# Three edits to a graph-attention and expert kernel: the first projection, the expert weights, the node listing

## The chip, the cores and the metric

The kernel runs on one core of one Trainium2 chip. The metric is the device time of one execution in microseconds (us); smaller is better. The profile is of one such execution.

## The reference

`x` is 6250 nodes by 512 features, `src` and `dst` are 100,000 edges. Everything is float32.

```
xn   = layernorm(x)
fs   = xn @ W_src + b_src; fd = xn @ W_dst + b_dst; fv = xn @ W_val + b_val   # 8 heads of 64
el   = sum over f of fs*attn_l;   er = sum over f of fd*attn_r                # one number per node and head
e    = leaky_relu(el[src] + er[dst])
rst  = segment softmax of e over dst, times fv[src], summed over dst
x1   = x + rst
xn1  = layernorm(x1)
logits = xn1 @ Wr + br;  expert = argmax over 8;  gate = softmax of one number = 1
out  = x1 + relu(xn1 @ W1[expert] + b1[expert]) @ W2[expert] + b2[expert]
```

## The kernel before, in words

Five stages follow one another, each a block of per-engine programs with a barrier behind it. A tile is 128 nodes; there are 49 tiles. SyncE (SP) issues the plain loads and stores of all stages, and each engine works strictly in the order of its program.

**Prepare** (`prepare_phase`). The 16 logit columns of the projection aren't made from full products: `W_src` is multiplied by `attn_l` element by element and summed over the 64 features of each head (8 columns), `W_dst` by `attn_r` likewise. In the kernel before, VectorE multiplies `W_src` (`attend_src`, line 267, four pieces of 128x512) and sums it (`fold(0)`, line 273, four reductions), normalises tile 0 (`normalise(0, 0, 0)`, lines 286 to 293), and then waits for `dst_attended`: POOL multiplies `W_dst` alone, four pieces on line 230. After that VectorE sums `W_dst` (`fold(1)`) and increments `proj_ready`. TensorE transposes tile 0 (line 447), waits for `proj_ready`, and in its first step transposes tile 1 *before* it projects tile 0 (`project`, line 455, 16 matmuls of 128x264); ScalarE copies each transposed tile out of PSUM (line 386). SP loads `W_src`, tile 0 of `x`, `W_dst`, `W_val`, tile 1, in that order. Every later tile repeats: normalise, transpose, project, evacuate.

**Message**. Gathers of node rows by POOL, softmax weights and message products on VectorE, segment sums on TensorE. The diff leaves it alone.

**Update** (`node_update_phase`). Per tile: SP loads the sums (`upd_agg`, 260 KB, line 967) and `x` (`upd_xt`, 256 KB, line 968) five tiles ahead into eight buffers and stores the new row (`x_rows`, 257 KB, line 972) from one of four buffers; ScalarE divides by the denominator (line 1051, eight pieces), takes a root (line 1057) and copies the transposed tile (line 1062); VectorE adds (line 1005), normalises; TensorE transposes and multiplies by the 8 routing columns. VectorE writes a row buffer again only when its store four tiles earlier has landed (`row_out`).

**Route** (`route_phase`). VectorE finds each node's expert and its place in a list sorted by expert. The list itself is made in seven chunks of seven tiles (`C = 7`): for a chunk VectorE makes `here` (line 1209, which tile of the list each node is in), `value[..., 0]` and `value[..., 1]` from it (lines 1211 and 1212), and `place` (line 1216, 128x896, the row within the list's tile); TensorE adds the chunk to the list with seven small matmuls (line 1247). For chunks 4 and 6 (`ON_POOL`) POOL makes `place` in 14 pieces on line 1161. At the end VectorE makes the table of each list tile's expert (lines 1219 to 1223) and, when TensorE's last matmul is done, the node numbers (lines 1225 to 1229). At the start of this stage SP issues the loads of the two biases (1 and 2 MB) and of both weights of all eight experts (16 loads of 512 KB, lines 1153 and 1154).

**Experts** (`ffn_phase`). 56 list tiles: POOL gathers the rows, VectorE normalises, TensorE transposes and multiplies by the two weights of the tile's expert, VectorE adds, POOL scatters. It begins when all weights have landed and the list is known.

## Time and profile before

| | us |
|---|---|
| median of 3 runs (lowest to highest) | 1751.94 (1750.99 to 1752.94) |
| the profiled execution's own time | 1752.64 |
| its span, first to last instruction | 1750.5 |
| busy: PE / DVE / POOL / ACT | 1479.8 / 1282.4 / 964.4 / 531.9 |
| prepare, message | 0 to 233, 233 to 1312 |
| update, route, experts | 1312 to 1459, 1459 to 1492, 1492 to 1750.5 |

PE is TensorE's matmuls, PEld its weight loads, DVE is VectorE, ACT ScalarE, POOL GpSimd, SPq, ACTq and POOLq what these engines' sequencers do, DMA issues above all. In a row of the timeline "x4" means four merged instructions, and the brackets hold how long the engine had been idle and who released it. PEclk is TensorE's granted clock as a share of full speed. The DMA share is the mean time that packets took on the 16 DMA engines, so it may exceed 1 where packets overlap. The shares of busy time are averages over stages with different limits; the stages are read one by one.

### The profile page before, as it was taken

How to read it: one execution, taken by the hardware profiler on the slowest of the kernel's cores; microseconds unless marked ns; L12 is line 12 of the kernel's file. 1: busy time of each engine (PE TensorE's matmuls, PEld its weight loads, DVE VectorE, ACT ScalarE, POOL GpSimd, SP SyncE). 2: the span in 40 equal slices, each digit the busy share in tenths (PEclk: the TensorE clock that was granted, in tenths of full speed). 3: DMA queues.
4: the chain of work that ended last, by engine and by line, in shares of the span. 5: the costliest groups of instructions: out<-in, count | busy, mean ns of one | idle time of the engine just before them, and what ended most of it. 6: DMA issues, size and time to landing. Idle time of an engine off the chain costs nothing. (4 is left out here: it accounts for less than half of the span.)

```text
span 1750.5 us, 40495 instructions
## 1 busy us (share of the span) xinstructions
PE 1479.8 (85%) x8584; PEld 1204.4 (69%) x8585; DVE 1282.4 (73%) x3469; ACT 531.9 (30%) x2033; POOL 964.4 (55%) x1093
## 2 busy tenths in 40 slices
PE   4999939888888888888898888988787994799996
PEld 3888827667676767766677667777666993566664
DVE  5756568878878878877888768888758998455553
ACT  1321112222222222223222323332219991122221
POOL 2300047777777777777777777777730003444442
PEclk9999969999999899999899989999995555899998
DMA  5444458878888888888888888888849987433331
GB/s 190 143 133 133 130 173 236 237 236 243 242 252 242 243 247 248 248 239 269 249 247 254 254 249 259 267 259 254 255 135 302 284 269 270 134 124 120 121 117 41
DMA packets 136685, 374.16 MB, mean 214 GB/s; under 512 B 23344, under 2 KB 27442, under 8 KB 136204
## 3 DMA queue, kind: packets, MB, share of 16 engines
q0 software_dynamic: 75968, 250.03, 48.8%
q1 hardware_dynamic: 52316, 93.79, 16.3%
q10 hardware_dynamic: 8208, 28.58, 4.9%
q14 instruction: 171, 1.40, 0.2%
q8 instruction: 22, 0.36, 0.1%
HBM read 320.29 MB, written 54.70 MB: 214 GB/s over the span
## 5 line engine op out<-in xcount | busy, mean ns | idle before, releaser
L584 POOL DMA_INDIRECT msg_rows<-node_table,msg_index x832 | 794.2, 955 | 237.8 <-issue 225.9
L855 PE MATMUL msg_ps_sum<-msg_message,msg_hot 128*128 128x260 f32 x3328 | 841.9, 408 | 28.8 <-DVE msg_message L643 23.6
L855 PEld LDWEIGHTS msg_ps_sum<-msg_message,msg_hot 128*128 128x128 f32 x3328 | 650.0, 201 | 135.7 <-issue 33.1
L643 DVE TENSOR_TENSOR msg_message<-msg_rows,msg_ps_chain 128x2048 f32<-128x2048 f32 x208 | 473.4, 2276 | 0.0
L757 ACT COPY msg_stage<-logit 128x48 bf16 x832 | 190.6, 231 | 175.0 <-issue 102.9
L840 PEld LDWEIGHTS msg_ps_chain<-msg_stage,msg_hotT 128*128 128x128 bf16 x2496 | 87.1, 96 | 174.5 <-issue 138.1
L840 PE MATMUL msg_ps_chain<-msg_stage,msg_hotT 128*128 128x16 bf16 x2496 | 93.5, 170 | 124.3 <-ACT msg_stage L757 116.0
L625 DVE TENSOR_SCALAR msg_hot<-lane,step_dst 128x128 f32<-128x128 f32 x832 | 187.3, 297 | 0.0
L455 PE MATMUL prp_ps_v<-proj,prp_xT 128*128 128x264 f32 x784 | 184.6, 389 | 0.0
L763 ACT ACTIVATE msg_ps_chain<-msg_z 128x32 f32<-128x32 f32 x208 | 41.8, 201 | 447.3 <-DVE msg_z L637 327.2
L455 PEld LDWEIGHTS prp_ps_v<-proj,prp_xT 128*128 128x128 f32 x784 | 146.7, 192 | 23.1
L634 DVE TENSOR_TENSOR msg_z<-msg_rows,msg_ps_chain 128x32 f32<-128x32 f32 x208 | 38.2, 183 | 121.4 <-issue 89.7
L1289 POOL DMA_INDIRECT out<-ffn_yo,nodes x56 | 56.7, 1013 | 119.4 <-DVE ffn_yo L1317 119.4
L1161 POOL TENSOR_SCALAR rou_place<-lane,rou_row_of 128x128 bf16<-128x128 f32 x14 | 15.6, 1133 | 183.9 <-DVE rou_row_of L1204 183.9
L1379 PE MATMUL ffn_ps_h<-w,ffn_xT 128*128 x448 | 108.2, 385 | 4.0 <-ACT ffn_xT L1349 3.4
L1394 PE MATMUL ffn_ps_y<-w,ffn_hT 128*128 x224 | 105.4, 593 | 0.6 <-ACT ffn_hT L1354 0.6
L1051 ACT ACTIVATE upd_rst<-upd_agg,upd_den 128x64 f32<-128x64 f32 x392 | 98.8, 337 | 8.8 <-DVE upd_den L998 8.8
L1316 DVE TENSOR_TENSOR ffn_yo<-ffn_ps_y,b2b 128x512 f32<-128x512 f32 x56 | 38.7, 692 | 74.4 <-PE ffn_ps_y L1394 74.4
L1379 PEld LDWEIGHTS ffn_ps_h<-w,ffn_xT 128*128 128x128 f32 x448 | 81.8, 193 | 14.6 <-issue 5.4
L1094 PEld LDWEIGHTS upd_ps_r<-upd_wr,upd_xT 128*128 128x128 f32 x392 | 89.5, 333 | 0.0
L575 POOL MEMSET msg_junk<- 1x9 f32 x1 | 0.1, 98 | 157.8 <-POOLq L125 157.8
L1094 PE MATMUL upd_ps_r<-upd_wr,upd_xT 128*128 128x8 f32 x392 | 83.9, 344 | 0.0
(188 smaller groups left out, 1310.9 us busy)
## 6 DMA issues: line engine op xcount, KB each, us to landing
msg_dst_wide<-dst_rows ACTq DMA_DIRECT2D x52, 512.0 KB
msg_rows<-node_table,msg_index POOLq DMA_INDIRECT x832, 3.9
node_table<-prp_row SPq DMA_DIRECT2D x49, 260.0 KB, 2.1
sums<-msg_out SPq DMA_DIRECT2D x49, 260.0 KB, 4.1
upd_agg<-sums SPq DMA_DIRECT2D x49, 260.0 KB, 3.7
x_rows<-upd_row SPq DMA_DIRECT2D x49, 257.0 KB, 3.9
prp_xt<-in_x SPq DMA_DIRECT2D x48, 256.0 KB, 2.8
upd_xt<-in_x SPq DMA_DIRECT2D x48, 256.0 KB, 4.5
```

The source lines that it names most:

```text
L455: ins = pe.matmul(ps_v[s][:, half, 0:PROJ // 2], xT[:, s, k * P:(k + 1) * P], w.proj[:, k, half * (PROJ // 2):(half + 1) * (PROJ // 2)], s ...
L584: pool.indirect_dma_start(out=rows[:, r, j], out_offset=None, in_=table, in_offset=bass.IndirectOffsetOnAxis(ap=index[:, r, j:j + 1], axis ...
L625: ins = dve.tensor_scalar(hot[:, q, j], c.lane[:, :], c.step_dst[:, bass.ds(g * G + j, 1)], None, ALU.is_equal)
L643: dve.tensor_tensor(message[:, b, :, 0:D].rearrange("p g (h f) -> p g h f", h=H), rows[:, q, :, 0:D].rearrange("p g (h f) -> p g h f", h=H ...
L757: ins = act.copy(stage[:, b, j].rearrange("p a l -> p (a l)"), c.logit3[:, bass.ds(at, 6 * H)])
L840: ins = pe.matmul(ps_er[e][:, j], hotT[:, e, j], stage[:, b, j, part], start=part == 0, stop=part == 2)
L855: ins = pe.matmul(ps_sum[:, half * BANK:][:, bass.ds(at, SUM // 2)], hot[:, q, j], message[:, q % 2, j, half * (SUM // 2):(half + 1) * (SU ...
L1051: ins = act.activation(rst[:, s, h * HD:(h + 1) * HD], agg[:, r, h * HD:(h + 1) * HD], ACT.Identity, scale=den[:, s, h:h + 1])
L1094: ins = pe.matmul(ps_r[s][:, :], xT[:, s, k * P:(k + 1) * P], wr[:, k], start=k == 0, stop=k == KC - 1)
L1289: pool.indirect_dma_start(out=y, out_offset=bass.IndirectOffsetOnAxis(ap=c.nodes[:, t:t + 1], axis=0), in_=yo[:, t % 2], in_offset=None, b ...
L1379: ins = pe.matmul(ps_h[:, s], xT[:, s, k * P:(k + 1) * P], f.w1[:, k, bass.ds(e * HID, HID)], start=k == 0, stop=k == KC - 1)
L1394: ins = pe.matmul(ps_y[s][:, :], hT[:, s, k * P:(k + 1) * P], f.w2[:, k, bass.ds(e * D, D)], start=k == 0, stop=k == HC - 1)
```

## The change

**Prepare.** `W_dst` is loaded ahead of tile 0 of `x`. VectorE now waits for `W_dst` as well and multiplies and sums its first two pieces; POOL multiplies the other two. Then VectorE normalises tile 0, sums POOL's two pieces, and increments `proj_ready`. TensorE projects tile 0 straight behind its own transposes, and tile 1 is transposed after that.

**Update.** The expert weights' buffers are taken before this stage. In each of its first six passes of eight tiles SP loads one expert's first weight (third tile of the pass) and second weight (seventh tile). The route stage loads the biases and experts 6 and 7.

**Route.** `here` gets a buffer for every chunk. ScalarE makes `value[..., 0]` of all seven chunks, and `place` of chunks 4 and 6 as relu(1 - (lane - row)^2): seven 128x128 squares and one 128x896 relu each. POOL has chunk 5 alone, VectorE chunks 0 to 3. TensorE waits for ScalarE's counters too.

```diff
@@ prepare, SP
             sp.dma_start(w.wlog[:, 0], W_src.rearrange("(k p) n -> p k n", p=P)).then_inc(src_w_in, 16)
+            sp.dma_start(w.wlog[:, 1], W_dst.rearrange("(k p) n -> p k n", p=P)).then_inc(dst_w_in, 16)
             load(0, 0)
-            sp.dma_start(w.wlog[:, 1], W_dst.rearrange("(k p) n -> p k n", p=P)).then_inc(dst_w_in, 16)
@@ prepare, POOL
-            for k in range(KC):
+            for k in range(KC // 2, KC):
                 ins = pool.tensor_tensor(w.wlog[:, 1, k], w.wlog[:, 1, k], w.attn[:, 1], ALU.mult)
@@ prepare, VectorE
-            attend_src()
-            fold(0)
+            attend(0, KC)
+            fold(0, 0, KC)
+            dve.wait_ge(attn_in[1], 16)
+            dve.wait_ge(dst_w_in, 16)
+            attend(1, KC // 2)
+            fold(1, 0, KC // 2)
             normalise(0, 0, 0)
             dve.wait_ge(dst_attended, 1)
-            fold(1).then_inc(proj_ready, 1)
+            fold(1, KC // 2, KC).then_inc(proj_ready, 1)
@@ prepare, TensorE
             pe.wait_ge(proj_ready, 1)
+            project(0, 0)
+
             def step(i, r, k):
                 if exists(i + 1):
                     transpose(i + 1, (r + 1) % 2)
-                project(i, r % 2)
+                if not isinstance(i, int) or i > 0:
+                    project(i, r % 2)
@@ update, SP
+            def load_first(e):
+                sp.dma_start(f.w1[:, :, bass.ds(e * HID, HID)], W1[bass.ds(e, 1)].rearrange("o (k p) n -> p (o k) n", p=P)).then_inc(f.loaded, 16)
...
             def step(i, r, k):
                 if exists(i + 5):
                     load(i + 5, (r + 5) % R)
+                if r == 2:
+                    load_first(k)
+                if r == 6:
+                    load_second(k)
                 if not isinstance(i, int) or i > 0:
                     store(i - 1, (r + 3) % 4)
@@ route
-    ON_POOL = (4, 6)
+    ON_POOL, ON_ACT = (5,), (4, 6)
...
-            for e in range(NX):
+            for e in range(NT // 8, NX):
...
+        @block.scalar
+        def _(act):
+            def value_lanes(ch):
+                at = slice(C * ch, C * ch + C)
+                act.wait_ge(here_ready, ch + 1)
+                act.activation(value[:, at, 0], here[:, at], ACT.Identity, scale=lane1[:, 0:1]).then_inc(lanes_valued, 1)
+
+            def place_chunk(ch, n):
+                for j in range(C):
+                    t = C * ch + j
+                    act.activation(square[:, j], c.lane[:, :], ACT.Square, bias=away[:, t:t + 1]).then_inc(squared, 1)
+                act.wait_ge(squared, C * (n + 1))
+                act.activation(place[:, C * ch:C * ch + C], square[:, :, :], ACT.Relu, bias=c.ones[:, 0:1],
+                               scale=-1.0).then_inc(placed_act, 1)
+                act.wait_ge(placed_act, n + 1)
+
+            value_lanes(0)
+            act.wait_ge(away_ready, 1)
+            place_chunk(ON_ACT[0], 0)
+            for ch in range(1, 4):
+                value_lanes(ch)
+            place_chunk(ON_ACT[1], 1)
+            for ch in range(4, NC):
+                value_lanes(ch)
@@ route, VectorE
-                link(dve.tensor_tensor(here[:, :, :], c.count[:, 0:FT].unsqueeze(1).broadcast_to([P, C, FT]),
-                                       tile_of[:, at].unsqueeze(2).broadcast_to([P, C, FT]), ALU.is_equal))
-                dve.tensor_scalar(value[:, at, 0], here[:, :, :], lane1[:, 0:1], None, ALU.mult)
-                link(dve.tensor_tensor(value[:, at, 1], here[:, :, :], first_node[:, at].unsqueeze(2).broadcast_to([P, C, FT]),
-                                       ALU.mult))
-                dve.engine_nop().then_inc(valued, 1)
-                if ch not in ON_POOL:
+                dve.tensor_tensor(here[:, at], c.count[:, 0:FT].unsqueeze(1).broadcast_to([P, C, FT]),
+                                  tile_of[:, at].unsqueeze(2).broadcast_to([P, C, FT]), ALU.is_equal).then_inc(here_ready, 1)
+                if ch == 0:
+                    dve.wait_ge(rows_known, 1)
+                    dve.tensor_scalar(away[:, :], row_of[:, :], -1.0, None, ALU.mult).then_inc(away_ready, 1)
+                dve.wait_ge(here_ready, ch + 1)
+                dve.tensor_tensor(value[:, at, 1], here[:, at], first_node[:, at].unsqueeze(2).broadcast_to([P, C, FT]),
+                                  ALU.mult).then_inc(valued, 1)
+                if ch not in ON_POOL + ON_ACT:
```

The order of the instructions at three places. First TensorE at the start of the prepare stage; `prp_ps_t` takes the transposes (four per tile), `prp_ps_v` the projection (16 matmuls per tile, listed as 8 instructions). Before:

```order
L447 MATMUL prp_ps_t<-ident,prp_xn 128x128 x8
L455 MATMUL prp_ps_v<-proj,prp_xT 128x264 x8
L447 MATMUL prp_ps_t<-ident,prp_xn 128x128 x4
L455 MATMUL prp_ps_v<-proj,prp_xT 128x264 x8
L447 MATMUL prp_ps_t<-ident,prp_xn 128x128 x4
```

Now:

```order
L451 MATMUL prp_ps_t<-ident,prp_xn 128x128 x4
L459 MATMUL prp_ps_v<-proj,prp_xT 128x264 x8
L451 MATMUL prp_ps_t<-ident,prp_xn 128x128 x8
L459 MATMUL prp_ps_v<-proj,prp_xT 128x264 x8
L451 MATMUL prp_ps_t<-ident,prp_xn 128x128 x4
```

The transposes of tile 1 have moved from ahead of the first projection to behind it, where those of tile 2 also stand.

Second VectorE at the same place, as one piece of the difference (L286 to L293 is the normalisation of tile 0):

```order
 L267 TENSOR_TENSOR wlog<-wlog,attn 128x512 x4
 L273 TENSOR_REDUCE proj<-wlog 128x8 x4
-L286 BN_STATS prp_stats<-prp_xt 128x6
-L110 TENSOR_SCALAR junk<-junk 1x1
-L288 BN_AGGR prp_mv<-prp_stats 128x2
-L291 RECIPROCAL prp_rstd<-prp_std 128x1
-L293 TENSOR_SCALAR prp_xn<-prp_xt,prp_mv,prp_rstd 128x512
-L273 TENSOR_REDUCE proj<-wlog 128x8 x4
+L267 TENSOR_TENSOR wlog<-wlog,attn 128x512 x2
+L273 TENSOR_REDUCE proj<-wlog 128x8 x2
+L286 BN_STATS prp_stats<-prp_xt 128x6
```

Two products and two reductions of `W_dst` now stand ahead of tile 0's normalisation; two of the four reductions behind it are gone.

Third SP in the update stage, around its third tile, with the loads `upd_agg` and `upd_xt` and the store `x_rows`. Before:

```order
L972 DMA x_rows<-upd_row 128x514
L967 DMA upd_agg<-sums 128x520
L968 DMA upd_xt<-in_x 128x512
L972 DMA x_rows<-upd_row 128x514
L967 DMA upd_agg<-sums 128x520
```

Now:

```order
L979 DMA x_rows<-upd_row 128x514
L974 DMA upd_agg<-sums 128x520
L975 DMA upd_xt<-in_x 128x512
L982 DMA w<-in_L_ffn_W 128x4x256
L979 DMA x_rows<-upd_row 128x514
L974 DMA upd_agg<-sums 128x520
```

One weight load stands between a tile's loads and the next store, on one tile in four.

## Rows read from the trace of the kernel before

**Rows 1.** Busy time by stretch: prepare, the update's filling, update, route, experts.
```profile
core 0: us, PE busy (x) PEld busy (x) DVE busy (x) ACT busy (x) POOL busy (x), PEclk, DMA share, GB/s
32.00:233.00 201.00, 195.28 (x987) 165.45 (x985) 122.86 (x364) 44.98 (x125) 13.64 (x14) 1.00 0.40 129
...
1315.00:1323.00 8.00, 0.00 (x0) 0.00 (x0) 4.78 (x17) 6.26 (x22) 0.00 (x0) 0.50 1.05 380
1334.00:1440.00 106.00, 100.89 (x464) 97.33 (x463) 98.19 (x349) 103.71 (x386) 0.00 (x0) 0.50 0.95 286
1465.00:1486.00 21.00, 4.08 (x35) 3.00 (x35) 19.78 (x47) 0.00 (x0) 14.15 (x14) 0.50 1.04 370
...
1502.00:1700.00 198.00, 193.41 (x844) 135.67 (x845) 105.67 (x187) 45.48 (x94) 90.42 (x92) 1.00 0.37 119
```

**Rows 2.** Timeline, first 37 us: start, duration, engine, line, operation [idle before <- releaser].
```profile
8.73 2.50 DVE L267 TENSOR_TENSOR wlog<-wlog,attn 128x512 f32<-128x512 f32 x4 [4.02 <-DMA wlog<-in_L_gnn_W_src]
...
11.27 2.47 DVE L273 TENSOR_REDUCE proj<-wlog 128x8 f32<-128x512 f32 x4
...
15.23 0.55 DVE L293 TENSOR_SCALAR prp_xn<-prp_xt,prp_mv,prp_rstd 128x512 f32<-128x512 f32 x1
15.65 4.93 POOL L230 TENSOR_TENSOR wlog<-wlog,attn 128x512 f32<-128x512 f32 x4 [12.51 <-DMA wlog<-in_L_gnn_W_dst]
...
16.98 0.59 ACT L386 COPY prp_xT<-prp_ps_t 128x512 f32<-128x512 f32 x1 [2.05 <-PE prp_ps_t L447]
...
20.61 2.46 DVE L273 TENSOR_REDUCE proj<-wlog 128x8 f32<-128x512 f32 x4 [4.84 <-POOL wlog L230]
...
26.14 5.88 PE L455 MATMUL prp_ps_v<-proj,prp_xT 128*128 128x264 f32 x16
...
32.30 3.73 PE L455 MATMUL prp_ps_v<-proj,prp_xT 128*128 128x264 f32 x16
```

**Rows 3.** DMA issues of the update: KB each, median us from issue to landing.
```profile
upd_xt<-in_x SPq DMA_DIRECT2D x35, 256.0 KB, 4.5
...
x_rows<-upd_row SPq DMA_DIRECT2D x34, 257.0 KB, 4.0
```

**Rows 4.** Timeline of the update: one row buffer stored, and written again.
```profile
1424.50 0.35 SPq L972 DMA_DIRECT2D x_rows<-upd_row  x1
...
1432.37 0.68 DVE L1005 TENSOR_TENSOR upd_row<-upd_xt,upd_rst 128x512 f32<-128x512 f32 x1
```

**Rows 5.** Timeline of the route stage's listing and its end.
```profile
1471.85 15.63 POOL L1161 TENSOR_SCALAR rou_place<-lane,rou_row_of 128x128 bf16<-128x128 f32 x14 [183.87 <-DVE rou_row_of L1204]
1471.93 0.69 DVE L1209 TENSOR_TENSOR rou_here<-count,rou_tile_of 128x392 bf16<-128x392 f32 x1
...
1474.65 0.56 DVE L1209 TENSOR_TENSOR rou_here<-count,rou_tile_of 128x392 bf16<-128x392 f32 x1
...
1475.24 0.42 DVE L1211 TENSOR_SCALAR rou_value<-rou_here,rou_lane 128x392 bf16<-128x392 bf16 x1
...
1475.57 0.56 DVE L1212 TENSOR_TENSOR rou_value<-rou_here,rou_first_node 128x392 bf16<-128x392 bf16 x1
1476.17 1.13 DVE L1216 TENSOR_TENSOR rou_place<-lane,rou_row_of 128x896 bf16<-128x896 f32 x1
...
1477.23 0.55 DVE L1209 TENSOR_TENSOR rou_here<-count,rou_tile_of 128x392 bf16<-128x392 f32 x1
...
1488.06 0.61 DVE L1219 TENSOR_TENSOR rou_reached<-count,rou_cum 1x448 f32<-1x448 f32 x1
...
1488.13 0.84 PE L1247 MATMUL rou_ps_list<-rou_value,rou_place 128*128 128x112 bf16 x7 [0.56 <-DVEq L1214]
...
1489.77 0.22 DVE L1225 COPY rou_listed_f<-rou_ps_list 128x56 f32<-128x56 f32 x1
```

**Rows 6.** Timeline of ScalarE in the prepare stage: 128x128 with a bias, and 128x896.
```profile
81.72 2.15 ACT L402 ACTIVATE prp_step_rows<-prp_edge_rows,prp_block_start 128x128 f32<-128x128 int32 x7
...
84.59 0.94 ACT L434 CAST prp_dst<-prp_step_rows 128x896 bf16<-128x896 f32 x1
```

More of the change, by code:

```diff
@@ L262, in constants, with attend, fold @@
                     dve.memset(bits[:, :, j:j + 1], float(1 << j))
-            def attend_src():
-                for k in range(KC):
-                    ins = dve.tensor_tensor(w.wlog[:, 0, k], w.wlog[:, 0, k], w.attn[:, 0], ALU.mult)
+            def attend(i, n):
+                for k in range(n):
+                    ins = dve.tensor_tensor(w.wlog[:, i, k], w.wlog[:, i, k], w.attn[:, i], ALU.mult)
                 link(ins)
-            def fold(i):
-                for k in range(KC):
+            def fold(i, first, last):
+                for k in range(first, last):
                     ins = dve.tensor_reduce(w.proj[:, k, D + i * H:D + (i + 1) * H], w.wlog[:, i, k].rearrange("p (h f) -> p h f", h=H), AX_X, ALU.add)
@@ L928, in _, with node_update_phase @@
             one_pass(NPASS - 1)
-def node_update_phase(nc, c, x, sums, x1_rows, Wr, br):
+def node_update_phase(nc, c, f, x, sums, x1_rows, Wr, br, W1, W2):
     R = 8
@@ L1134, in route_phase @@
         place = sb("place", [P, NT, P], BF16)
-        here = sb("here", [P, C, FT], BF16)
+        here = sb("here", [P, NT, FT], BF16)
+        away = sb("away", [P, NT])
+        square = sb("square", [P, C, P])
         value = sb("value", [P, NT, 2, FT], BF16)
@@ L1144, in route_phase @@
         rows_known, valued, listed = sem("rows_known"), sem("valued"), sem("listed")
-        placed, placed_far = sem("placed"), sem("placed_far")
+        placed, placed_far, placed_act = sem("placed"), sem("placed_far"), sem("placed_act")
+        here_ready, lanes_valued, away_ready, squared = sem("here_ready"), sem("lanes_valued"), sem("away_ready"), sem("squared")
         block = ctx.enter_context(nc.Block())
@@ L1236, in _ @@
             pe.matmul(ps_tot[:, :], c.ones16[:, :], flat, start=True, stop=True).then_inc(counted, 1)
-            near, far = 0, 0
+            near, far, on_act = 0, 0, 0
             for ch in range(NC):
                 pe.wait_ge(valued, ch + 1)
-                if ch in ON_POOL:
+                pe.wait_ge(lanes_valued, ch + 1)
+                if ch in ON_ACT:
+                    on_act += 1
+                    pe.wait_ge(placed_act, on_act)
+                elif ch in ON_POOL:
                     far += 1
@@ L1489, in gnn_ffn @@
         message_phase(nc, c, table, dst_rows, sums)
-        node_update_phase(nc, c, x, sums, x1_rows, Wr, br)
         f = FfnWeights(nc, ctx)
+        node_update_phase(nc, c, f, x, sums, x1_rows, Wr, br, W1, W2)
         route_phase(nc, c, f, W1, b1, W2, b2)
```

2 lines of the change are left out of this document (added).

## The prediction

> **What bounds the kernel now.** I read the stages first, as busy time by stretch, and then the timeline at the three places that the change touches. Prepare is bound by TensorE once it runs: 195.3 of 201 us busy [rows 1]. What is to be gained there lies ahead of that, in the 26 us before the first projection, and whatever is cut there moves every later instruction forward. The message stage isn't touched. The update is bound by ScalarE, 103.7 of 106 us, while TensorE is at the lower of its two clocks (0.50, 1.2 GHz) and the DMA engines show a share of 0.95 at 286 GB/s [rows 1]: the second resource near its end, and the one that the change loads. In the route stage VectorE is busy 19.8 of 21 us. The expert stage is TensorE's again, 193.4 of 198 us, and nothing in it changes. The stages stand between barriers, so gains and losses in different stages add.
>
> **Prepare: about 3.4 us less.** Before, VectorE finishes with W_src at 11.27 + 2.47 = 13.74, normalises tile 0 until 15.23 + 0.55 = 15.78, and waits for POOL, which gets W_dst at 15.65 and needs 4.93 us for four pieces; the reductions then run from 20.61 for 2.46 us to 23.07, and TensorE begins the first projection at 26.14, since the transposes of tile 1 stand ahead and need its normalisation [rows 2]. Now:
> - W_dst no longer has the 256 KB of x ahead of it. At 370 to 380 GB/s, the most that rows 1 show, these are 0.7 us, and other loads share the engines here, so 0.7 is an estimate from those rows, it lands near 15.0 and not at 15.65. VectorE stands still from 13.74 to 15.0, a wait that is new; behind it on that engine stands the normalisation of tile 0, for which TensorE waits.
> - Two products at 2.50/4 = 0.63 each make 1.25 us, two reductions at 2.47/4 make 1.23: VectorE is at 17.5. POOL needs 4.93/2 = 2.47 for its two and is done at 17.5 too.
> - Tile 0's normalisation takes 15.78 - 13.74, say 2.1 us, to 19.6 (it ends 3.9 us later than before). Two reductions, 1.23: `proj_ready` at 20.9 instead of 23.07. POOL's half is hidden under the normalisation.
> - From the end of the normalisation to the end of ScalarE's copy it takes 16.98 + 0.59 - 15.78 = 1.8 us [rows 2]: the copy is there at 21.4, later than `proj_ready`. TensorE begins the projection at 21.5 instead of 26.14: 4.6 us.
> - Given back: tile 1's transposes and ScalarE's copy of them used to be done under the first projection. Before, the second projection started 32.30 - (26.14 + 5.88) = 0.3 us behind the first. Now there are four transposes (16 matmuls of 264 columns take 3.73, so four of 128 some 0.5), a copy (0.59) and the handing over (0.1) between them, 1.15: 0.9 us back. The transposes of tile 2 fall into that gap.
> - The clock. The first projection took 5.88 us, the second 3.73 [rows 2], so the first ran part of its time at the lower level. Where the clock rises relative to the new start I can't read. If the whole first projection ran low it would be 2 x 3.73 = 7.5, 1.6 later. I take 0.3 of it and keep 0 and 1.6 as ends.
>
> 4.6 - 0.9 - 0.3 = 3.4, between 2.0 and 3.8. Nothing of the rest is pressed: loads of x and the edge indices are issued on SP at the same times as before, and their users stand behind the second and third projection, at 28 us and later. What is saved at the start moves the whole stage, as it is bound by TensorE without a break.
>
> One rule goes against this. Here VectorE multiplies two SBUF operands while POOL does the same, and no row of before has just that pair. In the listing, though, VectorE's `place`, two SBUF operands, takes 1.13 us while POOL runs 14 pieces in 15.63 us, 1.12 each, side by side and both without gaps [rows 5]: neither waits. The Trainium skill (SBUF — State Buffer, "SBUF: two separate sides") has VectorE and GpSimd share a pair of ports as an exclusive lock, also for a VectorE operation with two SBUF inputs against a GpSimd operation that reads SBUF; the listing's rows disagree for the forms there.
>
> **Update: no change, between 1 us less and 11 us more.** Twelve loads of 512 KB are 6.29 MB. At 286 GB/s [rows 1] the 117 us of full running, 1323 to 1440, move 33.5 MB; with the weights 39.8 MB, or 340 GB/s. Can the engines do it? In the filling, where SP issues loads without waiting, they reach 380 GB/s at a share of 1.05, and in the route stage 370 GB/s at 1.04 [rows 1]. So the 0.95 at 286 GB/s isn't a full pipe: packets last longer when the queue has just run dry, and that time should shrink when there is more in the queue. I take the 370. One weight load then is 0.524 MB / 370 GB/s = 1.4 us; it delays what stands behind it in the queue, the store of a tile and the next tile's loads. Cover: a row buffer is written, stored 0.26 us later, and written again 1432.37 - 1424.50 = 7.9 us after that store's issue [rows 4]; the store lands in 4.0 [rows 3]. 3.9 us are free, and 1.4 to 2.8 fits. The loads of x are issued five tiles ahead, 13.5 us at 7.9/3 = some 2.6 to 2.7 us a tile, and land in 4.5 [rows 3]. On SP an issue costs about 0.35 us once in four tiles, ahead of a store that waits for VectorE anyway. The upper end, 11 us, is the rival below; the lower is noise.
>
> **Route: 3.2 us less.** A chunk with `place` takes VectorE from 1474.65 to 1477.23, 2.58 us: `here` 0.59 until the first product starts (1475.24), that 0.33 until the second (1475.57), this 0.60 until `place` (1476.17), and `place` 1.06 [rows 5]. Without the first product and without waiting for the second before `place`, a chunk with `place` is 0.59 + 0.50 + 1.06 = 2.15 (0.50: the second product's 0.60 less the wait for its end), one without 1.09. Before: 5 x 2.58 + 2 x 1.52 + 0.2 = 16.1, and 1471.93 to 1488.06 are 16.13. Now 4 x 2.15 + 3 x 1.09 + 0.2 for `away` + 0.1 = 12.2: VectorE alone would gain 3.9.
> ScalarE then matters. Seven 128x128 with a bias take 2.15 us and a 128x896 0.94 [rows 6]; with two handovers a `place` is about 3.5. A value of 128x392 lies between the two sizes: 2.15/7 = 0.31 for 128, 0.94 for 896, so (0.94 - 0.31) x 264/768 + 0.31 = 0.53, with the handover 0.6. Times from 1471.93: `here` 0 ready at 0.7; value 0 to 1.3; `place` 4 to 4.8; values 1 and 2 to 6.0; `here` 3 is ready at 7.4, value 3 to 8.0; `place` 6 to 11.5; values 4, 5, 6 to 12.1, 12.7, 13.3, where the last `here` is ready at 11.7. TensorE takes 0.84 for a chunk's seven matmuls [rows 5]; the last waits for the last value, or runs behind the two ahead of it, and ends near 14.5; VectorE's expert table is ready at 12.2 + 1.7 = 13.9. So the list ends at 14.6 where it ended at 1489.77 - 1471.93 = 17.8: 3.2 us. The end moves from VectorE to ScalarE. Bounds: 3.9 if ScalarE keeps up, 2.0 if its pieces cost a tenth more (1.2 of the 12 us).
> In the kernel before, 8.4 MB of weights and 3.1 MB of biases at 370 GB/s [rows 1] are 31 us from 1459, until 1490; without the move in the update a shorter listing would meet them. Now biases and two experts are 5.2 MB, 14 us, done by 1473. That edit gains nothing of its own: it clears the way for the listing.
>
> **Experts: 0**, with 1.5 us either way: the clock is low through the update and the listing, 0.50, and 1.00 in the experts [rows 1], so it rises at some point of the first matmuls; what such a start can cost is what the first projection lost, 5.88 - 3.73 = 2.1.
>
> **Sum.** 3.4 + 0 + 3.2 + 0 = 6.6 us less. The profiled execution took 1752.64 (span 1750.5 and 2.1 around it): 1746.0. It lies 0.7 above the median of the runs, 1751.94, so I forecast 1745.4.
>
> **Rivals.**
> - *The update becomes bound by the DMA engines* (slower than before). If the share of 0.95 means what it says, at most 286 / 0.95 = 301 GB/s are to be had with this mix of loads and stores. The 6.29 MB then need 20.9 us, of which 0.05 x 117 = 5.9 are free, and 3.9 are covered once by the row buffers: 11.1 us longer, VectorE waiting for `row_out`, ScalarE behind it. 1745.4 + 11.1 = 1756.5. The point: with 39.8 MB, nothing is lost down to 329 GB/s (39.8 MB in 117 + 3.9 us), the whole gain is lost at 312. For it: the share is 0.95, and no row of before has loads and stores mixed at over 300. Against it: 1.05 at 380. The Trainium skill (DMA: Bandwidth & Descriptors, "Latency and other measured facts") puts the access latency of HBM at 0.2 us on average and 2 us at high load; by that packets would last longer as the load grows, which would speak for this rival, and the filling's rows don't show it.
> - *VectorE and POOL block each other* in the products of W_dst: VectorE's two would wait for POOL's, 4 pieces in a row of 2 x 1.23 + 2 x 0.63 = 3.7 us instead of 1.25. Prepare gains 0.9 instead of 3.4: 1747.9. For it: the pair isn't in the trace. Against: the listing. It is the case that the ports' rule above would give.
> - *ScalarE is late in the listing*: a gain of 1.5 to 2: 1746.9.
>
> **How the numbers follow.** Forecast 0.66, ports 0.13, ScalarE late 0.10, update bound by DMA 0.11 (of this, about half slower than before, the rest a loss that eats the gain). A measurement here tells about 0.2%, 3.5 us, from no change: the border is 1748.4. Forecast and late ScalarE lie beyond it nearly always, the ports' case mostly: faster 0.80; same 0.13; slower 0.07. The range: 3.8 + 3.9 + 1 less is 1743 at the low end, with 1 us more for the clock 1742; at the high end both small rivals together give 1749, and a little of the update's loss 1750.
>
> **What would show it.** Right: the first projection starts at 21 to 22 us, the prepare stage ends near 230; the update keeps 2.70 us a tile at about 340 GB/s and no wait of VectorE for a store appears; the weight loads land within the update; the listing takes near 14.6 us with ScalarE's last value as TensorE's releaser. Wrong: VectorE's products of W_dst taking over 1.3 us together; landings of `x_rows` of 8 us and more; gaps of ScalarE in the update.

## The result and the profile after

The changed kernel takes 1747.63 us (median of 20 runs, 1744.78 to 1750.03), the kernel before beside it 1752.1 (20 runs, 1748.6 to 1756.39). The ratio is 0.9976, 95% interval 0.9971 to 0.9982: 4.2 us less by the ratio, 4.5 by the medians. 6.6 less were forecast. Run once more beside the last experiments, it took 1748.3 (12 runs) against 1751.42, ratio 0.9985 (0.9977 to 0.9994), 2.6 us less. Both intervals exclude no change, so it is faster both times, and both times by less than forecast. By the prediction's own border of 0.2% the first measurement (0.24%) counts as faster and the second (0.15%) doesn't.

The profiled executions differ by more, 1752.64 against 1745.64. The stages say where. Each begins with the first instruction of its own: a memset of POOL for message, the load of the routing weights on SP for update, a memset of VectorE for route, the first gather for experts.

| us | before | after | after, second profile |
|---|---|---|---|
| first projection starts | 26.14 | 24.07 | 23.62 |
| prepare ends | 234.26 | 233.73 | 233.33 |
| message lasts | 1076.72 | 1074.17 | 1077.37 |
| update lasts | 148.16 | 148.02 | 148.26 |
| route lasts | 32.99 | 29.28 | 29.29 |
| of it, first `here` to first gather | 20.20 | 16.49 | 16.49 |
| experts last | 258.4 | 258.5 | 258.4 |

Two stages changed: prepare by 0.5 to 0.9 us, the listing by 3.7. Together these are 4.2 to 4.6 us. The first measurement shows that (4.2 by the ratio, between 3.2 and 5.1); the second shows less (2.6, between 1.1 and 4.0), and only from 3.2 to 4.0 do the two agree. The message stage's code is the same in every kernel here. In the fourteen profiles of this study it lasted 1073.5 to 1079.1 us, with no order by the change, and the 2.5 us by which the first profile of the changed kernel is short there are of this scatter. The stages that the change touches can be read from one profile; the total can't.

Busy time by stretch of the changed kernel: prepare, update, listing, experts. It answers [rows 1].

```profile
core 0: us, PE busy (x) PEld busy (x) DVE busy (x) ACT busy (x) POOL busy (x), PEclk, DMA share, GB/s
32.00:233.00 201.00, 195.13 (x976) 165.23 (x974) 120.84 (x358) 44.16 (x123) 13.62 (x14) 0.99 0.40 128
...
1331.00:1437.00 106.00, 101.34 (x465) 97.76 (x464) 98.63 (x350) 103.96 (x387) 0.00 (x0) 0.50 1.01 338
...
1462.00:1482.00 20.00, 4.64 (x44) 3.83 (x45) 19.04 (x44) 10.30 (x23) 7.28 (x7) 0.50 0.44 165
1495.00:1695.00 200.00, 195.34 (x855) 137.13 (x855) 106.14 (x188) 45.87 (x96) 92.14 (x93) 1.00 0.37 119
```

In the update the engines are as busy as before, at 338 instead of 286 GB/s. Its DMA issues in the 117 us of full running, columns as in [rows 3]:

```profile
x_rows<-upd_row SPq DMA_DIRECT2D x42, 257.0 KB, 4.9
upd_xt<-in_x SPq DMA_DIRECT2D x41, 256.0 KB, 5.2
w<-in_L_ffn_W SPq DMA_DIRECT2D x11, 512.0 KB, 6.0
```

The stores land 0.9 us later than in [rows 3] and the loads of `x` 0.7, both within their cover. VectorE waits for a store once in the whole stage, for 0.25 us.

The start of prepare, timeline; it answers [rows 2]:

```profile
11.18 2.46 DVE L273 TENSOR_REDUCE proj<-wlog 128x8 f32<-128x512 f32 x4
15.92 2.36 DVE L267 TENSOR_TENSOR wlog<-wlog,attn 128x512 f32<-128x512 f32 x2 [2.27 <-DMA wlog<-in_L_gnn_W_dst]
15.97 3.43 POOL L230 TENSOR_TENSOR wlog<-wlog,attn 128x512 f32<-128x512 f32 x2 [12.83 <-DMA wlog<-in_L_gnn_W_dst]
18.31 1.28 DVE L273 TENSOR_REDUCE proj<-wlog 128x8 f32<-128x512 f32 x2
19.37 2.48 POOL L234 TENSOR_TENSOR blog<-blog,attn 128x512 f32<-128x512 f32 x2
...
21.09 1.04 DVE L293 TENSOR_SCALAR prp_xn<-prp_xt,prp_mv,prp_rstd 128x512 f32<-128x512 f32 x1
...
23.34 0.58 ACT L390 COPY prp_xT<-prp_ps_t 128x512 f32<-128x512 f32 x1 [2.55 <-PE prp_ps_t L451]
...
24.07 5.18 PE L459 MATMUL prp_ps_v<-proj,prp_xT 128*128 128x264 f32 x16 [0.77 <-ACT prp_xT L390]
...
30.36 3.83 PE L459 MATMUL prp_ps_v<-proj,prp_xT 128*128 128x264 f32 x16 [0.24 <-ACT prp_xT L390]
```

W_dst landed at 15.9, no earlier than before. Two products took VectorE 2.36 us where four had taken 2.50, and two took POOL 3.43 where four had taken 4.93 [rows 2]. One by one, VectorE's first, POOL's first and VectorE's second look like this:

```profile
15.92 0.69 DVE L267 TENSOR_TENSOR wlog<-wlog,attn 128x512 f32<-128x512 f32 x1 [2.27 <-DMA wlog<-in_L_gnn_W_dst]
15.97 1.76 POOL L230 TENSOR_TENSOR wlog<-wlog,attn 128x512 f32<-128x512 f32 x1 [12.83 <-DMA wlog<-in_L_gnn_W_dst]
...
16.53 1.75 DVE L267 TENSOR_TENSOR wlog<-wlog,attn 128x512 f32<-128x512 f32 x1
```

VectorE's first takes 0.69 us, as alone. POOL's takes 0.5 more than the 1.26 of one of its products alone, and VectorE's second 1.07 more than its 0.68: it ends 0.55 us behind POOL's first. They took turns.

The listing; it answers [rows 5]:

```profile
1468.62 7.28 POOL L1181 TENSOR_SCALAR rou_place<-lane,rou_row_of 128x128 bf16<-128x128 f32 x7 [180.13 <-DVE rou_row_of L1249]
1468.71 0.69 DVE L1254 TENSOR_TENSOR rou_here<-count,rou_tile_of 128x392 bf16<-128x392 f32 x1
...
1469.96 2.14 ACT L1194 ACTIVATE rou_square<-lane,rou_away 128x128 f32<-128x128 f32 x7
...
1470.99 0.65 DVE L1254 TENSOR_TENSOR rou_here<-count,rou_tile_of 128x392 bf16<-128x392 f32 x1
...
1472.13 1.04 ACT L1196 ACTIVATE rou_place<-rou_square,ones 128x896 bf16<-128x896 f32 x1
...
1473.21 0.65 DVE L1254 TENSOR_TENSOR rou_here<-count,rou_tile_of 128x392 bf16<-128x392 f32 x1
...
1479.89 1.65 ACT L1189 ACTIVATE rou_value<-rou_here,rou_lane 128x392 bf16<-128x392 bf16 x3
...
1480.61 2.12 PE L1298 MATMUL rou_ps_list<-rou_value,rou_place 128*128 128x112 bf16 x21 [1.97 <-DVE rou_value L1260]
...
1482.83 0.22 DVE L1272 COPY rou_listed_f<-rou_ps_list 128x56 f32<-128x56 f32 x1 [0.32 <-PE rou_ps_list L1298]
```

A chunk with `place` takes VectorE 1473.21 - 1470.99 = 2.22 us instead of 2.58. The list is complete 1482.83 - 1468.71 = 14.1 us after the first `here`, before it was 17.8.

POOL's row in [rows 5] is 14 pieces merged into one, and its mean of 1.12 us hides two kinds of piece. First all 14 pieces of the kernel before (min/median/max in ns), then one piece and the `place` of VectorE beside it in the changed kernel:

```profile
L1161 POOL TENSOR_SCALAR rou_place<-lane,rou_row_of x14: 613/1026/1591, 1471.8 to 1485.9; 128x128 bf16<-128x128 f32 x14
```

```profile
1469.88 1.58 POOL L1181 TENSOR_SCALAR rou_place<-lane,rou_row_of 128x128 bf16<-128x128 f32 x1
...
1469.99 1.08 DVE L1263 TENSOR_TENSOR rou_place<-lane,rou_row_of 128x896 bf16<-128x896 f32 x1
```

In the kernel before nine of the 14 take 0.61 to 1.03 us and five take 1.59, and each of these five lies beside one of VectorE's five `place`; in the changed kernel three of seven take 1.58 to 1.59, beside three `place`. VectorE's `place` takes 1.08 in the changed kernel beside POOL, and 1.08 too for the fourth, when POOL is done. So in the listing POOL loses about 1 us to each `place`, and VectorE nothing.

The last tiles of prepare hold something that the prediction didn't look at. Timeline before, and then after:

```profile
220.77 0.69 DVE L286 BATCH_NORM_STATS2 prp_stats<-prp_xt 128x6 f32<-128x512 f32 x1 [3.85 <-DMA prp_xt<-in_x]
...
222.97 0.66 PE L447 MATMUL prp_ps_t<-ident,prp_xn 128*128 128x128 f32 x4 [3.00 <-DVE prp_xn L293]
223.46 7.29 PE L455 MATMUL prp_ps_v<-proj,prp_xT 128*128 128x264 f32 x32
```

```profile
218.54 0.69 DVE L286 BATCH_NORM_STATS2 prp_stats<-prp_xt 128x6 f32<-128x512 f32 x1 [3.47 <-DMA prp_xt<-in_x]
...
220.73 0.66 PE L451 MATMUL prp_ps_t<-ident,prp_xn 128*128 128x128 f32 x4 [2.62 <-DVE prp_xn L293]
221.22 8.97 PE L459 MATMUL prp_ps_v<-proj,prp_xT 128*128 128x264 f32 x32
```

VectorE waits 3.5 to 3.9 us for the last tile of `x`, and TensorE for VectorE. In this execution of the changed kernel the 32 matmuls behind the gap took 8.97 us instead of 7.29, at a lower mean clock (0.83 in the stretch 221 to 231 us, 1.00 in 223 to 231 of before). That took back 1.7 of the 2.2 us by which tile 46 had been ahead. In the second profile the same 32 took 7.29 us.

### The profile page after: what moved, and what is told of

Same layout as the page of the kernel before. It is cut to its first block and busy times, and to the rows that moved or that the text cites. A ratio compares the mean times of both kernels' runs of the same rounds, so it can differ in the third digit from the quotient of the medians.

```text
span 1743.7 us, 40516 instructions
## 1 busy us (share of the span) xinstructions
PE 1471.7 (84%) x8584; PEld 1201.8 (69%) x8585; DVE 1283.5 (74%) x3464; ACT 541.9 (31%) x2056; POOL 955.7 (55%) x1084
## 5 line engine op out<-in xcount | busy, mean ns | idle before, releaser
L1181 POOL TENSOR_SCALAR rou_place<-lane,rou_row_of 128x128 bf16<-128x128 f32 x7 | 7.3, 1053 | 180.1 <-DVE rou_row_of L1249 180.1
L1430 PEld LDWEIGHTS ffn_ps_h<-w,ffn_xT 128*128 128x128 f32 x448 | 81.9, 193 | 14.6 <-issue 5.4
```

What stands on the lines that cost most here:

```text
L1430: ins = pe.matmul(ps_h[:, s], xT[:, s, k * P:(k + 1) * P], f.w1[:, k, bass.ds(e * HID, HID)], start=k == 0, stop=k == KC - 1)
```

## The experiments

What a kernel does to prepare I read from the start of VectorE's evacuation of a tile out of PSUM (`prp_row`, line 298 of the changed kernel), in us against before; less than zero is earlier. Between tile 2 and tile 45 this difference moves by less than 0.2 us in every kernel, since TensorE bounds the stage.

| tile | after | after, second profile | prep_only | at_once | serial | dve_all | last_only | last_split | v_best |
|---|---|---|---|---|---|---|---|---|---|
| 0 | -2.78 | -1.58 | -1.56 | -2.19 | -3.30 | -5.69 | -1.05 | -1.54 | -5.22 |
| 1 | -1.84 | -0.64 | -0.62 | -1.25 | -2.36 | -4.75 | -1.05 | -0.60 | -4.28 |
| 46 | -2.23 | -0.94 | -0.91 | -1.38 | -2.43 | -4.69 | -3.83 | -3.28 | -7.07 |
| 48 | -0.55 | -0.94 | -0.91 | -1.38 | -0.74 | -3.00 | -4.23 | -3.68 | -7.47 |

### The parts alone

`prep_only`, `route_only` and `update_only` are the kernel before with one part of the change each; `no_prep` is the changed kernel without the first.

```diff
# prep_only: the prepare stage of the change, the rest as before
# route_only: its route stage; all weights are still loaded there
-            for e in range(NT // 8, NX):
+            for e in range(NX):
# update_only: its update stage, route as before but for
-            for e in range(NX):
+            for e in range(NT // 8, NX):
```

> The kernel before with the prepare stage's edits alone. Theory A (each stage gives what its own trace shows, and the parts add): the first projection starts near 24.1 us and the second near 30.4, 1.9 ahead of before, VectorE's two products of W_dst take about 2.4 us and POOL's two 3.4; the whole is 2.0 us faster, between 1 and 3. Theory B (a part of the stage's gain is given back further on, in the prepare stage's last tiles, where TensorE waits for the last tile's load and the clock may fall): second projection as in A, the whole only 0 to 1 us faster.

Measured: 1751.2 us (12 runs) against 1752.13, ratio 0.9991 (0.9982 to 1.0). The time is theory B's, but its reason isn't: the kernel is 0.62 us ahead at tile 1 and 0.91 at tile 48, so nothing is given back at the end. The first projection started at 24.04 as both theories have it, took 6.42 us, and so the second came at 31.57 and not at 30.4.

> The kernel before with the listing's edits alone; all weights are still loaded in the route stage. Theory A (the listing's 3.7 us don't need the weights' move): 3.7 us faster, and the first gather of the experts at 29.3 us after the stage's start. Theory B (the listing then ends ahead of the weights, which land about 31 us after the stage's start, and the first gather shares the engines with them): 2 to 3 us faster, the first expert tile's normalisation later behind its gather than the 3.5 us of before.

Measured: 1747.66 us (6 runs), ratio 0.9969 (0.9957 to 0.9982). The listing takes 16.49 us as with the whole change. The time is theory A's, or a little more; the sign of theory B is there too, as shown below.

> The kernel before with the weights' move alone. Theory A (the engines have room, nothing waits for the weights at the end): within 0.3 us of before; update stage 148.1 us from its first load to the route stage, as before. Theory B (the move is what costs the missing 1 us): 1 us slower, ScalarE's idle time in the update up by that.

Measured: 1752.16 us (11 runs), ratio 0.9995 (0.9986 to 1.0004), the update 148.59 us long. Theory A.

> The changed kernel with the prepare stage of before: weights in the update and ScalarE in the listing. Theory A: 3.7 us faster than before, so that with prep_only's 2.0 the sum is 5.7, more than the changed kernel's 4.5. Theory B (the whole change's 4.5 is all there is): this kernel 3.7 and prep_only 0.8, or this kernel 2.7 and prep_only 1.8.

Measured: 1748.49 us (12 runs), ratio 0.9978 (0.9968 to 0.9988). Theory B in its first form, 3.7 here and 0.8 for `prep_only`.

By the medians the prepare edit gains 0.9, the others 3.6, the move in the update alone 0.0, and 0.9 and 3.6 are the 4.5 of the whole. The interval of `prep_only` reaches from 0 to 3.2 us, so the time alone doesn't fix its size; in its trace prepare ends at 233.37 instead of 234.26. So the listing was worth what was forecast, or a little more, and prepare about a quarter of its 3.4.

What the early weights do shows in `route_only`, where they are still in flight at the first gather. Timelines of `route_only`, then of the changed kernel:

```profile
1487.21 1.04 POOL L1316 DMA_INDIRECT ffn_rows<-x_rows,nodes  x1 [9.30 <-SPq L1291]
...
1493.00 1.94 PE L1406 MATMUL ffn_ps_x<-ident,ffn_xn 128*128 128x128 f32 x8 [8.26 <-DVE ffn_xn L1338]
```

```profile
1485.20 1.04 POOL L1333 DMA_INDIRECT ffn_rows<-x_rows,nodes  x1 [9.29 <-SPq L1308]
...
1489.37 1.08 PE L1423 MATMUL ffn_ps_x<-ident,ffn_xn 128*128 128x128 f32 x4 [6.64 <-DVE ffn_xn L1355]
```

TensorE's first expert step comes 5.8 us behind the first gather instead of 4.2, and the expert stage of that profile is 1.2 us longer. The times don't show it: the median of `route_only` is even 0.8 us below that of `no_prep`, with overlapping intervals. What the move gives behind a shorter listing is therefore read from one profile, not from the runs.

### Who waits for whom in the products of W_dst: serial

```diff
+            pool.wait_ge(dve_products, 1)      # POOL, ahead of its two products
...
             attend(1, KC // 2)
+            dve.engine_nop().then_inc(dve_products, 1)
```

> The changed kernel, but POOL starts its two products of W_dst only when VectorE's two are done. Theory A (two products side by side block each other: VectorE 2.36 and POOL 3.43 us where 1.25 and 2.47 were computed): VectorE's two take 1.3 us and POOL's two 2.5, POOL is done within 0.6 us of where it was (19.4), and the first projection moves by less than 0.5 us. Theory B (they are slow for another reason, the x or W_val data landing beside them): VectorE's two stay at about 2.4 and POOL's at 3.4, and the first projection starts near 25.

Measured (one profiled run): 1747.99 us. Timeline of its start:

```profile
15.67 1.29 DVE L269 TENSOR_TENSOR wlog<-wlog,attn 128x512 f32<-128x512 f32 x2 [1.95 <-DMA wlog<-in_L_gnn_W_dst]
...
17.20 2.49 POOL L232 TENSOR_TENSOR wlog<-wlog,attn 128x512 f32<-128x512 f32 x2 [14.05 <-DVEq L349]
19.64 2.67 POOL L236 TENSOR_TENSOR blog<-blog,attn 128x512 f32<-128x512 f32 x2
19.77 1.42 DVE L295 TENSOR_SCALAR prp_xn<-prp_xt,prp_mv,prp_rstd 128x512 f32<-128x512 f32 x1
```

Theory A holds for the products: one behind the other they take 1.29 and 2.49 us, not 2.36 and 3.43, and POOL is done at 19.69. It was the running side by side that cost 1.07 on VectorE and 0.94 on POOL. The first projection starts at 23.12, 0.95 and 0.5 us earlier than in the two profiles of the changed kernel, where less than 0.5 was expected. The Trainium skill (SBUF — State Buffer, "SBUF: two separate sides") says that a VectorE operation with two SBUF inputs and a GpSimd operation that reads SBUF lock each other out for a whole instruction; for this pair the two traces agree, with the turns taken piece by piece. The normalised tile shows a second case: `prp_xn` takes 0.55 us in [rows 2]; beside POOL's products of the bias rows it takes 1.04 in the changed kernel and 1.42 here.

### Without the halves: dve_all

```diff
+            load(0, 0)
             sp.dma_start(w.wlog[:, 1], W_dst.rearrange("(k p) n -> p k n", p=P)).then_inc(dst_w_in, 16)
-            load(0, 0)
...
-            for k in range(KC // 2, KC):       # POOL: only the bias rows are left
-                ins = pool.tensor_tensor(w.wlog[:, 1, k], w.wlog[:, 1, k], w.attn[:, 1], ALU.mult)
...
+            normalise(0, 0, 0)                 # VectorE
             dve.wait_ge(attn_in[1], 16)
             dve.wait_ge(dst_w_in, 16)
-            attend(1, KC // 2)
-            fold(1, 0, KC // 2)
-            normalise(0, 0, 0)
-            dve.wait_ge(dst_attended, 1)
-            fold(1, KC // 2, KC).then_inc(proj_ready, 1)
+            attend(1, KC)
+            fold(1, 0, KC).then_inc(proj_ready, 1)
```

> The changed kernel, with x loaded ahead of W_dst again, and VectorE alone multiplying all four pieces of W_dst, behind the normalisation of tile 0; POOL has only the biases. Theory A (blocking, and the normalisation standing behind the wait for W_dst, cost the 2.6 us that the first projection lacks): W_dst at 15.7, products to 18.3, reductions to 20.8, first projection near 21.0 instead of 24.1; 2 to 3 us faster than the changed kernel at the second projection, and that in the whole if the clock takes nothing. Theory B (VectorE's work is what counts, whoever does it): four products and four reductions behind W_dst are 5 us and the projection starts no earlier than 23.

Measured: 1745.65 us (5 runs), ratio 0.9954 (0.9941 to 0.9968). Timeline:

```profile
15.19 0.55 DVE L288 TENSOR_SCALAR prp_xn<-prp_xt,prp_mv,prp_rstd 128x512 f32<-128x512 f32 x1
15.65 2.49 DVE L262 TENSOR_TENSOR wlog<-wlog,attn 128x512 f32<-128x512 f32 x4
...
18.18 2.46 DVE L268 TENSOR_REDUCE proj<-wlog 128x8 f32<-128x512 f32 x4
20.71 5.21 PEld L452 LDWEIGHTS prp_ps_v<-proj,prp_xT 128*128 128x128 f32 x16 [4.21 <-issue]
20.74 5.59 PE L452 MATMUL prp_ps_v<-proj,prp_xT 128*128 128x264 f32 x16 [3.84 <-DVE proj L268]
```

VectorE alone does the four products in 2.49 us, about what its two beside POOL took, and loses nothing to the wait, as tile 0 is normalised while W_dst is still coming. The first projection starts at 20.74, 2.9 to 3.3 us ahead of the changed kernel, and prepare ends at 231.26, 2.1 to 2.5 ahead of it. Theory A.

### Only the order on TensorE: at_once

```diff
# the kernel before, TensorE
             pe.wait_ge(proj_ready, 1)
+            project(0, 0)
+
...
-                project(i, r % 2)
+                if not isinstance(i, int) or i > 0:
+                    project(i, r % 2)
```

> The kernel before with one edit: tile 0 is projected straight behind its own transposes, tile 1 is transposed behind that. Loads, VectorE and POOL as before. Before, VectorE's last reduction of W_dst ends at 23.07 us and the first projection starts at 26.14; now it should start at 23.1 to 23.2. The second projection loses 0.9 of that to tile 1's transposes and copy: 30.2 instead of 32.3. Theory A (the order of TensorE's instructions is the larger part of the prepare stage's gain, the early W_dst and the halves for POOL add almost nothing): tile 1's evacuation comes 1 to 2 us earlier than before, as with the whole prepare edit (0.6 to 1.8), and the time is 1750.5 to 1752. Theory B (the split of W_dst is what gains): no gain at tile 1's evacuation.

Measured: 1749.55 us (12 runs) against 1751.42, ratio 0.9991 (0.9982 to 0.9999). The first projection starts at 23.42. The whole prepare edit (ratio 0.9991 too) starts it at 23.6 to 24.1. This is theory A, though the time lies 1 us below its range: by time and by tile 1 (-1.25, between the two profiles of the changed kernel) the order on TensorE gives what the whole edit gives, and no gain of the early load or of the halves for POOL is left to be seen.

### The last tile's load: last_split, last_only

```diff
-                n = NLAST if isinstance(i, int) and i == NT - 1 else P
-                sp.dma_start(xt[0:n, r], x[bass.ds(i * P, n), :]).then_inc(x_in[r], 16)
+                if isinstance(i, int) and i == NT - 1:
+                    sp.dma_start(xt[0:96, r], x[i * P:i * P + 96, :]).then_inc(x_in[r], 16)
+                    sp.dma_start(xt[96:NLAST, r], x[i * P + 96:N, :]).then_inc(last_in, 16)
+                    return
+                sp.dma_start(xt[:, r], x[bass.ds(i * P, P), :]).then_inc(x_in[r], 16)
...
+                    dve.wait_ge(last_in, 16)   # VectorE, last tile
```

`last_split` is the changed kernel with it, `last_only` the kernel before.

> The changed kernel, with the load of the prepare stage's last tile, 106 rows, made as one of 96 rows and one of 10. Theory A (a load of 106 rows is slow by its shape: it landed 7.1 us after its issue where 128 rows take 2.8, and TensorE stood 2.6 us): the load lands in about 3 us, VectorE doesn't wait for it, TensorE's gap is gone, and with it the low clock stretch behind it; 3 to 4.5 us faster than the changed kernel. Theory B (the last load is late for what else is in the queue): it still lands 6 us or more after its issue, nothing gained.

Measured: 1744.86 us (5 runs), ratio 0.9959 (0.9946 to 0.9973). Prepare ends at 230.57, 2.8 to 3.2 us ahead of the changed kernel: theory A. Timeline of TensorE:

```profile
219.34 0.60 PE L457 MATMUL prp_ps_t<-ident,prp_xn 128*128 128x128 f32 x4
219.78 7.29 PE L465 MATMUL prp_ps_v<-proj,prp_xT 128*128 128x264 f32 x32
```

> The kernel before with one edit: the last tile of x (106 rows) is loaded as 96 and 10 rows. Theory A (the load of 106 rows is slow by its shape, and VectorE and TensorE stand 3 us for it): the gap of TensorE before the last projections goes, the prepare stage ends near 231.5 instead of 234.26, the time is 2.5 to 3.2 us below before, 1749. Theory B (the gain seen with this edit in the changed kernel was only the lost clock behind the gap, 1.7 us, which the kernel before doesn't have): under 1.5 us.

Measured: 1748.77 us (12 runs) against 1751.42, ratio 0.9986 (0.9977 to 0.9995); prepare ends at 230.02. That is 4.2 us ahead of before; 1.05 of them stem from a first projection of 4.65 us in this execution (the table's tile 1), and the other 3.2 from the last tile. Theory A holds.

In both kernels the gap is gone. In the changed kernel the load of 106 rows, 212 KB, was issued at 211.48 and used at 218.54, 7.1 us later; a full tile of 256 KB lands in 2.8 (median of the issues around it). As 96 and 10 rows nothing waits for it, and in `last_only` the 96 rows land in 2.7. The Trainium skill (DMA: Bandwidth & Descriptors, "Why a DMA increments its semaphore by 16 and not by 1") has a transfer use the largest number of DMA engines, up to 16, that divides the slowest dimension on both sides. By that 106 = 2 x 53 rows go over two engines and 96 over all sixteen. The trace agrees. In the changed kernel, while nothing but this load was under way (columns as in the busy times above):

```profile
214.50:215.60 1.10, 1.10 (x7) 0.94 (x6) 0.54 (x2) 0.00 (x0) 0.00 (x0) 1.00 0.13 52
```

A DMA share of 0.13 is two of 16 engines busy, at 52 GB/s.

### More load on the update: extra_loads

```diff
+                if r in (0, 4):                # SP, two of a pass's eight steps
+                    wait(sp, extra, 16 * (2 * k + r // 4))
+                    sp.dma_start(scratch[:, :, :], W1[0].rearrange("(k p) n -> p k n", p=P)).then_inc(extra, 16)
```

> The changed kernel, whose update stage loads another 13 times 512 KB into a buffer that nobody reads, one load every four tiles: 53 MB in all, some 395 GB/s at the old pace. Theory A (the DMA engines give about 370 GB/s in this mix): the stage is bound by them, 148 us become 153 to 158, with VectorE waiting for stores. Theory B (the share of 1.01 at 336 GB/s was their limit): 148 becomes 165 or more. Theory C (room is left even at 395): stays below 150.

Measured (one profiled run): 1748.00 us. Busy time of its update:

```profile
1316.00:1433.00 117.00, 105.10 (x481) 101.08 (x481) 106.79 (x374) 113.93 (x423) 0.00 (x0) 0.50 1.05 378
```

With loads and stores mixed the engines reach 378 GB/s at a share of 1.05. The stage becomes 149.74 us long, 1.6 more, and VectorE waits for stores three times, 1.8 us together. By its time this is theory C, though the 395 GB/s weren't reached. That is where the queue begins to be felt, and the change stays some 40 GB/s below it.

### Both findings together: v_best

`v_best` is the changed kernel with the edits of `dve_all` and `last_split`; `after_again` is the changed kernel itself.

> The changed kernel with both edits that helped: x is loaded ahead of W_dst again and VectorE alone multiplies and sums all of W_dst behind tile 0's normalisation, POOL only adds up the biases; and the last tile of x is loaded as 96 and 10 rows. Theory A (the two gains add, since one lies ahead of the first projection and the other behind the last load): the first projection starts at 20.7, the prepare stage ends at 226 to 227.5, the listing at 16.5 us: 1741.0 to 1743. Theory B (the last tiles are then bound by something else, stores of the node table or the edge indices, or the run is bound by VectorE there): prepare ends at 230 as with the last tile's load alone, 1744.5.

> The changed kernel itself once more, beside the others on the same chip. Its first profile had the shortest message stage of all (1074.2 us against 1075.8 to 1077.3) and a first projection of 5.2 us where the same prepare stage alone had 6.4. Theory A (both are scatter of the clock from execution to execution): message stage nearer to 1076, the evacuation of tile 1 between 0.6 and 1.9 us ahead of before, median 1747 to 1748. Theory B (they belong to this kernel): 1074.2 and 1.8 again.

Measured: `v_best` 1742.2 us (6 runs), `after_again` 1748.3 (12 runs), before 1751.42. Ratios 0.995 (0.9937 to 0.9963) and 0.9985 (0.9977 to 0.9994). Timeline of `v_best`, and one row of the second profile of the changed kernel below it:

```profile
20.86 5.95 PE L458 MATMUL prp_ps_v<-proj,prp_xT 128*128 128x264 f32 x16 [3.94 <-DVE proj L272]
...
215.99 7.29 PE L458 MATMUL prp_ps_v<-proj,prp_xT 128*128 128x264 f32 x32
```

```profile
23.62 6.83 PE L459 MATMUL prp_ps_v<-proj,prp_xT 128*128 128x264 f32 x16 [0.77 <-ACT prp_xT L390]
...
222.52 7.29 PE L459 MATMUL prp_ps_v<-proj,prp_xT 128*128 128x264 f32 x32
```

The gains add, as theory A of `v_best` has it: prepare ends at 226.78, 7.5 us ahead of before and 6.6 ahead of the changed kernel beside it, and the medians are 6.1 apart. `v_best` is 9.2 us faster than before, where the change brought 3.1 by the medians beside it and 4.5 in the first measurement. Theory A of `after_again` holds too: the message stage took 1077.37 us and tile 1 was 0.64 ahead, so 1074.17 and 1.84 were scatter of the first profile.

## Why the prediction was right or wrong

The sign was right and the measured 1747.63 lies in the range. The forecast time was 2.2 us too low, which the width of the range (1742 to 1750) covers. One stage was mis-sized, prepare: 0.5 to 0.9 us instead of 3.4. The listing made up 0.5 of that. In prepare a rival's mechanism was at work, VectorE and POOL blocking each other, but it accounts for 1.5 of the 2.5 to 2.9 us that were missing; late data and the clock are the rest. The prediction's own sign of being wrong, VectorE's two products over 1.3 us, appeared, and three of its signs of being right didn't (first projection at 21 to 22, prepare ending near 230, ScalarE's value as TensorE's last releaser).

- **W_dst landing at 15.0: wrong.** It landed at 15.9 in the changed kernel and at 15.7 before. It was issued 0.5 us earlier, and from issue to landing it took 14.6 us instead of 13.7, at a DMA share of 0.95 and 0.96 from 3 to 15 us. Over the other profiles it was first used at 15.5 to 15.9 with the new order and at 15.4 to 15.9 with the old. The order of the two loads on SP bought nothing; why not, with 256 KB less ahead of it, no run settles.
- **Two products of VectorE in 1.25 us: wrong, 2.36.** This was the rival "VectorE and POOL block each other". I had set the listing's rows against it, POOL's 14 pieces at 1.12 us each "without gaps" [rows 5], and concluded that neither waits. That reading was wrong: 1.12 is the mean of pieces from 0.61 to 1.59, and the longest are those beside VectorE's `place`. The listing spoke for the rival. The prediction has these rows disagree with the Trainium skill (SBUF — State Buffer, "SBUF: two separate sides"); opened, they show POOL blocked for about 1 us by each `place`, as that section has it, though VectorE is never held up. The rival's price, prepare gaining 0.9 and a time of 1747.9, is close to what was measured, 0.5 to 0.9 and 1747.6, but by luck. It had VectorE wait for both of POOL's products, 3.7 us; VectorE waited for one, 2.36. The other 1.3 us of its price were made up by the late data, the slower normalisation and the clock. It had a chance of 0.13.
- **Tile 0's normalisation in 2.1 us: 0.4 short**, as `prp_xn` took 1.04 beside POOL. With 0.9 for the landing, 1.1 for the products and 0.4 here these are 2.4 of the 2.6 us by which the first projection started later than forecast, 24.07 and not 21.5. In the second profile it started at 23.62, as W_dst was there at 15.5.
- **Given back between the first two projections: right.** 30.36 - (24.07 + 5.18) = 1.11 us against 1.15.
- **The clock: the right kind of term, in the wrong place and too small.** The same prepare stage had its first projection in 5.18 us in one execution and in 6.83 in another, so its gain at tile 1 was 1.84 or 0.64; `prep_only`, `last_split` and `extra_loads`, with the same prepare code up to there, had 6.42, 6.60 and 6.31. The matmuls start 0.44 us apart up to the moment at which the granted clock rises and 0.22 apart behind it. That moment is 26.9 in the first profile, 29.8 in the second and 30.5 in before: in the second the projection started 2.5 us earlier and the clock rose only 0.75 earlier, which is 0.95 us lost where 0.3 was forecast. Where the first projection took 5.18, 1.7 us were lost behind the last tile's gap; where it took 6.83, nothing was. Prepare ends 0.5 and 0.9 us ahead. `serial` and `dve_all` also paid the 1.7 at the end, `prep_only` and `at_once` didn't. What decides between the two no run here isolates.
- **What is saved at the start "moves the whole stage", "without a break": wrong.** There is a break of 3 us at the last tile, in every kernel whose last load has 106 rows. It was in the timeline of before and I didn't read that far.
- **Update, no change: right.** 148.02 against 148.16, at 338 GB/s with 340 forecast, the landings of stores at 4.9, and one wait of 0.25 us for a store. The rival that took the share of 0.95 for a full pipe fell. `extra_loads` shows how far the cover goes.
- **Listing, 3.2 us less: 3.7.** VectorE's chunk is 2.22 against 2.15, TensorE's last matmuls end at 14.0 against 14.5. ScalarE was quicker than I reckoned (2.14 + 1.04 for `place`, so 3.2 and not 3.5; 1.65 for three values, 0.55 each and not 0.6). The profile names VectorE, not ScalarE, as releaser of the last 21 matmuls, and VectorE then waits 0.32 for TensorE: none of the three is late by much.
- **Experts, 0: right.** 258.5 against 258.4, and 258.1 to 258.8 in all other profiles but `route_only` (259.7) and `extra_loads` (257.9).

## What to carry to other kernels

Before an operation is halved between VectorE and POOL, find rows in which the two run side by side, and open them: a merged row's mean can hold short pieces and blocked ones, as POOL's 1.12 us did, and its minimum, median and maximum tell. Here VectorE needed 2.36 us for half of the products and 2.49 for all of them alone, and the plain order with VectorE alone was about 3 us quicker at the first projection. When a wait is to be moved ahead of other work, ask what stands behind it: the wait for W_dst held back a normalisation that had been free. And read the end of a stage as closely as its start: the 106 rows of the last tile cost 3 us by the profiles (2.5 by the runs), most of what the best part of the change gained.

## What the hardware showed

- VectorE's and POOL's products of two SBUF tensors side by side: 2.36 and 3.43 us; apart, 1.29 and 2.49. VectorE's 128x512 of one tensor and two scalars beside the same POOL operation: 1.04 and 1.42 us against 0.55.
- POOL's 128x128 of a tensor and a scalar: 0.61 to 0.67 us at its quickest, 1.59 beside VectorE's 128x896 of two SBUF tensors, which itself took 1.08 beside POOL and 1.08 alone.
- A load of 106 rows of 2 KB took about 7 us at a DMA share of 0.13, one of 128 rows 2.8.
- A DMA share of 0.95 at 286 GB/s was not a full pipe: the same mix ran at 338 (1.01) and, with more loads, at 378 (1.05).
- TensorE behind a gap of 2.6 to 3.0 us ran its next 32 matmuls in 8.97 us (gaps of 2.62, 2.93 and 3.04) or in 7.29 (2.69, 2.83 and 3.00); the length of the gap alone doesn't tell which.
